# An attention adapter: value operands joined, set-up reordered, the tokens' maxima in shared banks

### Which function is being tuned?

```python
ca = ctx[:, 508:512, :]; enc = ctx[:, :508, :]          # 4 tokens, 508 keys
hs = mha(x @ Wq, enc @ Wk, enc @ Wv)                     # 256 queries, 8 heads of 20
ca_q1 = einsum('btc,th->bch', ca, Wq_ca)[:, linspace(0, 95, 256).astype(int64), :]
ca_hs1 = mha(ca_q1, x, x)                                # computed for its 96 distinct rows
ca_hs2 = mha(ca_hs1 @ Wq, ca @ Wk_ca, ca @ Wv_ca)        # 4 keys a head
x = (hs + ca_hs2) @ Wout + b_out + x
```

### Which lines change?

High and low parts of the values lie side by side in one bf16 tile: `v` has 20 high, 20 low columns and one of ones (`AW` = 41), and so has `xv` for the tokens' branch. Each product then takes two matmuls of 41 columns instead of three of 21, 20 and 21, and VectorE adds the two halves with a `reduce_sum` before it multiplies (`whole_v`, `whole_q`). ScalarE's and VectorE's rounding of the output weights moves behind slot 1, the rounding of the tokens (`split_tokens`) to `ct` in slot 0. `vt`, `g2` and `vo` move from slots 2, 2 and 3 to slots 4, 5 and 6, and their operands get memory of their own. The tokens' maxima take the shared banks, two heads at a time in four fills, where they took two fills of the two-bank maxima tile. The tokens' `xv` and `qs` come behind the second half of the weighing.

```diff
@@ -1199,7 +1199,7 @@
-AV = AD + 1
+AW = 2 * AD + 1
...
@@ -1344,16 +1344,16 @@
-        if g < 4:
+        if g < 8:
...
-                                         [("g2",), ("vt",)], [("vo",)])[g]]
+                                         [], [], [("vt",)], [("g2",)], [("vo",)], [])[g]]
...
+        if (p := pair(g, WEIGH)) is not None:
+            out += [(1, ("weigh", p, group)) for group in (2, 3)]
...
-        if (p := pair(g, WEIGH)) is not None:
-            out += [(1, ("weigh", p, group)) for group in (2, 3)]
-        add(1, "top", 1, 0)
-        add(1, "top", 2, 1)
+        for n in range(4):
+            add(1, "top", 1 + n // 2, n)
...
@@ -1362,7 +1362,7 @@
-    ELSEWHERE = ("weigh", "top", "qs", "s2", "p2", "xv")
+    ELSEWHERE = ("weigh", "qs", "s2", "p2", "xv")
...
@@ -1405,8 +1405,7 @@
-        v_h = [sb(f"v_h{j}", [P, KT, AH, AV], BF16) for j in two]
-        v_l = [sb(f"v_l{j}", [P, KT, AH, AD], F16) for j in two]
+        v = [sb(f"v{j}", [P, KT, AH, AW], BF16) for j in two]
...
@@ -1460,15 +1464,12 @@
-        raw_kca, raw_vca = temporary(CDIM, HID), temporary(CDIM, HID)
+        raw_kca = temporary(CDIM, HID)
...
-        qk = temporary(CDIM, AH, HID)
...
-        v2_t = temporary(P, 2, NB * HT)
...
-        c_t = temporary(CDIM, NB, HT)
...
@@ -1683,7 +1681,7 @@
-                            act.wait_ge(emptied, order.read(("vo",)))
+                            act.wait_ge(emptied, max(order.read(("qk", 3)), order.read(("ct",))))
...
@@ -1697,7 +1695,7 @@
-                            nc.scalar.copy(xv_h[:, :, :, 0:AD], tokens(key[1])).then_inc(xv_hi, 1)
+                            nc.scalar.copy(xv[:, :, :, 0:AD], tokens(key[1])).then_inc(xv_hi, 1)
...
@@ -1711,6 +1709,13 @@
+            def split_output():
+                act.wait_ge(out_in, OUT_LOADS * 16)
+                act.wait_ge(zeroed, 8)
+                nc.scalar.copy(wv_h[:, :, 0:AD], raw_v[:, :].rearrange("p (h d) -> p h d", d=AD)).then_inc(rounded, 1)
+                nc.scalar.copy(wo_h[:, :], raw_o[:, 0, :])
+                nc.scalar.copy(wo_s[:, :], raw_o[0:3 * HB, 1, :]).then_inc(rounded, 1)
...
@@ -1718,13 +1723,10 @@
-            act.wait_ge(out_in, OUT_LOADS * 16)
-            act.wait_ge(zeroed, 8)
-            nc.scalar.copy(wv_h[:, :, 0:AD], raw_v[:, :].rearrange("p (h d) -> p h d", d=AD)).then_inc(rounded, 1)
-            nc.scalar.copy(wo_h[:, :], raw_o[:, 0, :])
-            nc.scalar.copy(wo_s[:, :], raw_o[0:3 * HB, 1, :]).then_inc(rounded, 1)
...
+                if g == 1:
+                    split_output()
...
@@ -1765,8 +1767,8 @@
-                    nc.vector.tensor_tensor(v_l[j][:, rows, :, :], bank_[:, :].rearrange("p (c h d) -> p c h d", c=2, d=APAD)[:, :, :, 0:AD],
-                                            v_h[j][:, rows, :, 0:AD], ALU.subtract).then_inc(emptied, 1)
+                    nc.vector.tensor_tensor(v[j][:, rows, :, AD:2 * AD], bank_[:, :].rearrange("p (c h d) -> p c h d", c=2, d=APAD)[:, :, :, 0:AD],
+                                            v[j][:, rows, :, 0:AD], ALU.subtract).then_inc(emptied, 1)
...
@@ -1794,10 +1796,12 @@
-                    sums = bank_[0:CDIM, 0:AH * AV].rearrange("p (h d) -> p h d", d=AV)
-                    nc.vector.reciprocal(recip_q[:, :], sums[:, :, AD]).then_inc(recip_q_ready, 1)
-                    dve.wait_ge(recip_q_ready, b + 1)
-                    nc.vector.tensor_tensor(hs1[:, :].rearrange("p (h d) -> p h d", d=AD), sums[:, :, 0:AD],
+                    sums = bank_[0:CDIM, 0:AH * AW].rearrange("p (h d) -> p h d", d=AW)
+                    nc.vector.reciprocal(recip_q[:, :], sums[:, :, 2 * AD]).then_inc(recip_q_ready, 1)
+                    nc.vector.reduce_sum(whole_q[:, :, :], sums[:, :, 0:2 * AD].rearrange("p h (part d) -> p h d part", part=2),
+                                         AX.X).then_inc(recip_q_ready, 1)
+                    dve.wait_ge(recip_q_ready, b * 2 + 2)
+                    nc.vector.tensor_tensor(hs1[:, :].rearrange("p (h d) -> p h d", d=AD), whole_q[:, :, :],
...
@@ -1880,25 +1884,29 @@
+                        if key[0] == "ct":
+                            split_tokens()
...
-                            dve.wait_ge(top_filled, b * 2 + n + 1)
-                            nc.vector.reduce_max(top_q[:, CDIM + 4 * n:CDIM + 4 * n + 4],
-                                                 max_bank[0:CDIM, :].rearrange("p (h k) -> p h k", h=4), AX.X).then_inc(top_read, 1)
+                            dve.wait_ge(filled, order.filled(key))
+                            nc.vector.reduce_max(top_q[:, CDIM + 2 * n:CDIM + 2 * n + 2],
+                                                 shared[order.bank(key)][0:CDIM, :].rearrange("p (h k) -> p h k", h=2), AX.X).then_inc(emptied, 1)
...
-                    groups = pv_bank[:, 0:4 * AV]
-                    nc.vector.reciprocal(recip[:, :], groups.rearrange("p (g d) -> p g d", d=AV)[:, :, AD]).then_inc(recip_ready, 1)
-                    dve.wait_ge(recip_ready, p + 1)
+                    groups = pv_bank[:, 0:4 * AW].rearrange("p (g d) -> p g d", d=AW)
+                    nc.vector.reciprocal(recip[:, :], groups[:, :, 2 * AD]).then_inc(recip_ready, 1)
+                    nc.vector.reduce_sum(whole_v[:, :, :], groups[:, :, 0:2 * AD].rearrange("p g (part d) -> p g d part", part=2),
+                                         AX.X).then_inc(recip_ready, 1)
+                    dve.wait_ge(recip_ready, p * 2 + 2)
...
-                    nc.vector.tensor_tensor(out, groups.rearrange("p (h t d) -> p h t d", h=2, t=QT)[:, :, :, 0:AD],
+                    nc.vector.tensor_tensor(out, whole_v[:, :, :].rearrange("p (h t) d -> p h t d", h=2),
...
@@ -1907,9 +1915,8 @@
-            split_tokens()
...
-                if g == 1:
+                if g == 2:
...
@@ -2047,7 +2054,7 @@
-                    every = c_t.rearrange("p b r -> p (b r)")
+                    every = c_t[:, :, :].rearrange("p b r -> p (b r)")
...
@@ -2082,7 +2089,6 @@
-                    after(pe, top_read, extra_fills(g, 1))
...
@@ -2110,30 +2116,28 @@
-                head, at = p % APAIRS * 2 + h, group * AV
+                head, at = p % APAIRS * 2 + h, group * AW
...
-                    nc.tensor.matmul(pv_bank[:, at:at + AV], hi, v_h[j][rows, c, head, :], start=c == 0, stop=False)
-                    nc.tensor.matmul(pv_bank[:, at:at + AD], hi, v_l[j][rows, c, head, :], start=False, stop=False)
-                    mm = nc.tensor.matmul(pv_bank[:, at:at + AV], lo, v_h[j][rows, c, head, :], start=False, stop=c == KT - 1)
+                    nc.tensor.matmul(pv_bank[:, at:at + AW], hi, v[j][rows, c, head, :], start=c == 0, stop=False)
+                    mm = nc.tensor.matmul(pv_bank[:, at:at + AW], lo, v[j][rows, c, head, :], start=False, stop=c == KT - 1)
...
-            def top(g, b, n):
+            def top(b, n):
...
-                after(pe, top_read, b * 2 + n)
-                after(pe, max_read, issued(g, MAX))
-                for h in range(4):
-                    mm = nc.tensor.matmul(max_bank[0:CDIM, h * SEQ:(h + 1) * SEQ], c_m[j][0:3 * HT, 4 * n + h, :],
+                bank_ = claim(("top", b, n))
+                for h in two:
+                    mm = nc.tensor.matmul(bank_[0:CDIM, h * SEQ:(h + 1) * SEQ], c_m[j][0:3 * HT, 2 * n + h, :],
...
-                mm.then_inc(top_filled, 1)
+                mm.then_inc(filled, 1)
...
@@ -2152,13 +2156,12 @@
-                    n, out = 0, bank_[:, h * AV:(h + 1) * AV]
+                    out = bank_[:, h * AW:(h + 1) * AW]
...
-                        for lhs, rhs in ((hi, xv_h), (hi, xv_l), (probs_ql[:, t, cols], xv_h)):
-                            mm = nc.tensor.matmul(out, lhs, rhs[:, t, h, :], start=n == 0, stop=n == 3 * QT - 1)
-                            n += 1
+                        nc.tensor.matmul(out, hi, xv[:, t, h, :], start=t == 0, stop=False)
+                        mm = nc.tensor.matmul(out, probs_ql[:, t, cols], xv[:, t, h, :], start=False, stop=t == QT - 1)
...
```

More of the change, by code:

```diff
@@ L1419, in adapter @@
         recip = sb("recip", [P, 4], F32)
+        whole_v = sb("whole_v", [P, 4, AD], F32)
         attn_th = sb("attn_th", [P, SEQ], BF16)
@@ L1428, in adapter @@
         vo = sb("vo", [P, 2, HID], F32)
+        raw_vca = sb("raw_vca", [CDIM, HID], F32)
+        qk = sb("qk", [CDIM, AH, HID], F32)
+        c_t = sb("c_t", [CDIM, NB, HT], F32)
+        v2_t = sb("v2_t", [P, 2, NB * HT], F32)
         r_s = [sb(f"r_s{j}", [P, SEQ], F32R) for j in two]
@@ L1431, in adapter @@
         top_q = sb("top_q", [CDIM, P], F32)
-        xv_h = sb("xv_h", [P, QT, AH, AV], BF16)
-        xv_l = sb("xv_l", [P, QT, AH, AV], F16)
+        xv = sb("xv", [P, QT, AH, AW], BF16)
         probs_q = sb("probs_q", [P, QT, WIDE], F32)
@@ L1436, in adapter @@
         recip_q = sb("recip_q", [CDIM, AH], F32)
+        whole_q = sb("whole_q", [CDIM, AH, AD], F32)
         hs1 = sb("hs1", [CDIM, HID], F32)
@@ L1508, in adapter @@
         cm_ready = sem("cm_ready")
```

(19 more changed lines are left out.)

### What did one profiled run look like?

One profiled execution on the slowest core, in us unless ns is written; L12 is line 12 of the kernel. 1 busy time (PEld: TensorE's weight loads), 2 busy tenths in 40 slices (PEclk: granted clock), 3 DMA queues, 4 the chain that ended last, 5 costly groups with the idle time before them and its releaser, 6 DMA issues. The chain is left out here.

```text
span 1368.8 us, 39773 instructions
## 1 busy us (share of the span) xinstructions
PE 1269.4 (93%) x16892; PEld 1078.5 (79%) x16892; DVE 959.5 (70%) x1742; ACT 779.8 (57%) x1420; POOL 809.2 (59%) x866
## 2 busy tenths in 40 slices
PE   4998999985999999999889999999999999999598
PEld 3677777764889998999767888888888888887498
DVE  4578778844777777777556867676777777776376
ACT  2277666644656665665445656566665656554265
POOL 2078877656655554565525666565666656566455
PEclk9999999957999999999969999999999999999699
DMA  6001110002000000000010000000010000000000
GB/s 132 21 12 50 50 35 2 1 1 71 2 1 2 2 3 2 2 2 2 2 42 7 2 8 2 8 2 8 2 49 2 2 2 2 2 2 2 14 16 25
DMA packets 31993, 20.42 MB, mean 15 GB/s; under 512 B 21415, under 2 KB 30347, under 8 KB 31819
## 3 DMA queue, kind: packets, MB, share of 16 engines
q1 hardware_dynamic: 31819, 17.88, 5.1%
HBM read 16.56 MB, written 1.31 MB: 13 GB/s over the span
## 5 line engine op out<-in xcount | busy, mean ns | idle before, releaser
L530 POOL TENSOR_TENSOR cross_probs_l<-cross_probs 128x1024 f16<-128x1024 f32 x160 | 302.9, 1895 | 54.4 <-ACT cross_probs L614 54.4
L614 ACT ACTIVATE cross_probs<-cross_score 128x1024 f32<-128x1024 f32 x160 | 164.0, 1025 | 189.1 <-PE cross_score L844 189.1
L698 DVE TENSOR_REDUCE cross_top<-cross_max 128x2 f32<-128x1024 f32 x160 | 195.7, 1223 | 63.6 <-PE cross_max L818 63.6
L1615 POOL TENSOR_TENSOR ad_probs_l<-ad_probs 128x1024 f16<-128x1024 f32 x64 | 120.9, 1895 | 92.0 <-ACT ad_probs L1689 91.6
L530 POOL TENSOR_TENSOR self_probs_l<-self_probs 128x1024 f16<-128x1024 f32 x80 | 151.7, 1896 | 1.2 <-ACT self_probs L614 1.2
L864 PEld LDWEIGHTS cross_pv<-cross_v_h,cross_probs 128*128 128x128 bf16 x1280 | 116.7, 98 | 37.9 <-issue 26.8
L614 ACT ACTIVATE self_probs<-self_score 128x1024 f32<-128x1024 f32 x80 | 81.9, 1024 | 110.8 <-PE self_score L844 110.7
L864 PE MATMUL cross_pv<-cross_v_h,cross_probs 128*128 128x65 bf16 x1280 | 135.0, 196 | 6.0 <-POOL cross_probs_l L530 5.1
L865 PE MATMUL cross_pv<-cross_v_l,cross_probs 128*128 128x64 f16 x1280 | 133.7, 194 | 0.0
L866 PE MATMUL cross_pv<-cross_v_h,cross_probs_l 128*128 128x65 bf16 x1280 | 133.4, 193 | 0.0
L844 PE MATMUL cross_score<-cross_qk_h 64*128 64x256 f32 x640 | 120.4, 373 | 0.0
(11 more groups left out here) (439 smaller groups left out, 4788.8 us busy)
## 6 DMA issues: line engine op xcount, KB each, us to landing
ad_ctx_rows<-in_ctx SPq DMA_DIRECT2D x8, 192.0 KB, 2.8
cross_ctx_rows<-in_ctx SPq DMA_DIRECT2D x8, 192.0 KB, 2.6
sw_raw<-in_L_xattn_wq SPq DMA_DIRECT2D x2, 640.0 KB, 6.3
sw_raw<-in_L_xattn_wk SPq DMA_DIRECT2D x2, 640.0 KB, 4.7
sw_raw<-in_L_xattn_wv SPq DMA_DIRECT2D x2, 640.0 KB, 4.8
cw_raw<-in_L_xattn_wq SPq DMA_DIRECT2D x2, 640.0 KB, 5.2
lr_raw<-in_L_xattn_w_ff SPq DMA_DIRECT2D x2, 640.0 KB
out<-x_rows SPq DMA_DIRECT2D x8, 160.0 KB, 1.9
```

Of the source, the lines that this page charges most:

```text
L530: nc.gpsimd.tensor_tensor(probs_l[:, n % PR, :, :].rearrange("p j k -> p (j k)"), whole, whole.bitcast(BF16)[:, 1::2], ALU.subtract).then_ ...
L614: nc.scalar.activation(probs[:, n % PR, :, :].rearrange("p j k -> p (j k)"), score_bank[:, :], ACT.Exp, scale=SCALE).then_inc(exped, 1)
L698: nc.vector.reduce_max(out, scores, AX.X).then_inc(max_read, 1)
L1615: nc.gpsimd.tensor_tensor(probs_l[:, n % PR, :, :].rearrange("p j k -> p (j k)"), whole, whole.bitcast(BF16)[:, 1::2], ALU.subtract).then_ ...
```

### How fast was the old version?

| what | before |
|---|---|
| time, median of 3 | 1370.0 us (1367.2 to 1371.5) |
| profiled execution, its time and span | 1370.66 us, span 1368.8 us |
| busy share of the span: PE, DVE, ACT, POOL | 93%, 70%, 57%, 59% |
| weighing matmuls of the adapter, L2119 to L2121 | 3 x 512, the first at 70.5 us, the last at 301.6 us |
| DVE reduce of the tokens' maxima, L1890 | 96 x 1024 elements, 1.21 us each |
| DVE reduce of a pair's maxima, L1878 | 128 x 1016 elements, 1.21 us each |
| DVE multiply after weighing, L1901 | 128 x 80 elements, 0.24 us each |
| constant products on PE | g2 40.47 to 46.82 us, vt to 48.96 us, vo 56.67 to 59.83 us |

### Did it help?

| what | before | changed |
|---|---|---|
| median of 20 runs | 1369.89 us (1363.86 to 1372.35) | 1364.1 us (1356.23 to 1370.61) |
| profiled execution, span | 1368.8 us | 1360.8 us |
| busy share: PE, DVE, ACT, POOL | 93, 70, 57, 59% | 92, 72, 57, 59% |
| first maxima reduce of slot 2, of slot 7, of slot 33 | 36.19, 85.52, 280.53 us | 25.39, 65.31, 273.45 us |

What follows compares the result with a forecast made beforehand. TensorE was taken to set the adapter stage's pace, VectorE close behind and limiting the slot after the change. 1370 - 11 (start) - 2 (constant products) - 8 (steady part) = 1349 us, range 1332 to 1366.

Steps and rivals of the forecast that it cites:

- the start: Beginning of the kernel: the output weights' wait moves behind slot 1, so slot 2 begins at about 24 us; 11 us less.
- the constant products: g2, vt and vo, moved to slots 4 to 6, may run there at the faster matmul pace; 2 us gained.
- the slots: Steady part of the adapter stage: 640 fewer matmuls against added VectorE work; 8 us gained.
- its upper end: Slow end of the range, 1366 us: a head gain half lost again.
- TensorE's 16 us: Steady part: 512 weighing and 128 token matmuls go, 0.025 us each; half of the 16 us counted, 8 us.
- The rival: Slots: VectorE limits and pays its added 15 us, shared banks add 0.3 us waits; 1376 us, chance of slower 0.05.

### Why was the prediction wrong?

**The direction was right, the size was not.** Forecast were 21 us: 11 from the start, 2 from the constant products, 8 from the slots. Measured were 5.8 us (1369.89 to 1364.1). The set-up reordered alone gained 11.7 us, so the rest of the change cost some 6 us where it was to gain 8. The time itself lay inside the range of 1332 to 1366 us, but for another reason than its upper end named: an instruction that the prediction did not price cost 19.2 us, and without that cost the kernel took 1344.89 us, 4 below the forecast of 1349.

**The cause: a multiply that got both inputs from SBUF.** The sum of the high and low halves was written to SBUF, and the multiply behind it read it together with reciprocals that also lay in SBUF. Before, its first input was PSUM. VectorE's instruction then waits while GpSimd is in the middle of one of its own: 24 of the 40 multiplies began during a GpSimd instruction, and 22 of them were stretched, from 0.24 us up to 1.47 and from 0.32 up to 1.89 us. Each of the 22 ended 0.09 to 0.18 us behind the GpSimd instruction, and the 40 together took 25.4 us instead of 10.3. With nothing changed but the reciprocals' place, 4 and 8 columns of PSUM instead of SBUF, every multiply took 0.24 or 0.32 us again (24 of them still began during a GpSimd instruction) and the kernel took 1344.89 us, 19.2 us less than 1364.1. With the sums moved to PSUM and the reciprocals left in SBUF it took 1346.1 us, against 1364.5 us for the changed kernel beside it on the same chip. So it is the pair of SBUF inputs, not the reciprocal's place. The Trainium skill has this rule, in "SBUF — State Buffer": a VectorE instruction with two SBUF inputs contends with a GpSimd instruction that reads SBUF (section "Who interferes with whom"), and the one that comes second blocks until the first has ended (section "Summary: rules for kernel authors"). The traces agree, with the 22 ends at 0.09 to 0.18 us; VectorE was the second each time. A sum (`tensor_reduce`, one input) was never stretched: 0.28 to 0.30 us in all 32, 20 of which began during a GpSimd instruction.

**The step that failed: the price of what stands behind the sum.** The prediction added "a sum of 160 elements per slot, an estimated 0.3 us" and left the multiply at its old price. The estimate of the sum was right, 0.29 us. The missing term was the multiply's change of operand, 15.1 us on VectorE, which was already busy 84% of the time (33.70 of 40 us) and so had little room to hide it. The kernel before already had such an instruction, a small multiply of the tokens' branch with both inputs in SBUF (minimum, median and maximum in ns):

```profile
L1814 DVE TENSOR_TENSOR ad_p2n<-ad_p,ad_rec x8: 327/511/912, 95.0 to 300.0; 96x32 f32<-96x32 f32 x8
```

All 8 began during a GpSimd instruction and ended 0.04 to 0.05 us behind it. In the changed kernel the one of them that met no GpSimd instruction took 0.19 us. So the price could have been read before the change was made.

**The half of TensorE's 16 us came out by luck.** The prediction took 640 x 0.025 us of TensorE and counted half, 8 us. The spacing is right: matmuls of 41 columns issue every 0.025 us like those of 21 (0.18 us each, starts at 129.72, 129.75, 129.77 us in the kernel with the reciprocals in PSUM). The outcome looks right too: with three matmuls in place of two, and no sums, the changed kernel took 1353.57 us, and with two matmuls, sums and no collision 1344.89, 8.7 us less. But where both ran at 2.4 GHz the two were equally long: 50.29 and 50.39 us for slots 7 to 13, and 130.5 and 130.8 us for all 18 such slots. So at full clock the sums cancelled the fewer matmuls, and the difference between the two traces, 11.8 us over 26 slots, lies in the slots in which the clock of the one with three matmuls fell (its trace is of an execution of 1359.27 us). Even without sums (1335.64 us), the fewer matmuls gave an estimated 3.4 us over 26 slots at full clock, not the 13 us of 520 x 0.025: the premise that TensorE sets the pace of a slot does not hold at that clock.

**The start came as forecast, and kept less of its lead.** Slot 2 began 12.0 us earlier (11 forecast). The moved constant products, put at 2 us, gave more at first: slot 7, behind them, began 20.2 us earlier. One reason shows in the pair of maxima matmuls, which drops from 0.79 to 0.50 us at 33.65 us in the changed kernel and at 68.89 us in the kernel before. But the set-up's part alone was worth 11.7 us in the end (1369.47 to 1357.79), against 13 for both terms. In a trace of it, of an execution of 1362.2 us, slots 7 to 33, with the same work as before, took 202.2 us instead of 195.0, at a mean granted clock of 0.89 instead of 0.95, and the same time as before in the 16 slots at 2.4 GHz in both. TensorE was at 1.2 GHz for longer; what made the clock fall more often there is not settled.

**The rival, half right.** It had VectorE as the limit with its added work paid in full, and waits of 0.3 us a slot from the three shared banks, in sum 1376 us (1370 - 13 + 15 + 9.3 gives 1381, so its sum was off as well). The banks did not come true: with them and the new set-up, but with three matmuls, the kernel took 1353.57 us, against 1357.79 for the set-up alone. VectorE's added work did cost time: the sums 9.3 us and the collisions 19.2 us.

**How the 19.2 us arise from 15.1.** Slots 7 to 33 took 208.1 and 208.5 us in two traces of the changed kernel and 188.1 and 188.4 us in the two kernels without the pair of inputs. In the 18 slots that ran wholly at 2.4 GHz both in the changed kernel and with the reciprocals in PSUM, the difference was 129.8 - 124.9 = 4.9 us, an estimated 7.0 us over 26 slots. The other 15.2 us lie in the 8 slots in which the changed kernel's clock fell: 0.92 on the mean in both traces with the collisions and 1.00 in both without. The kernels with three matmuls and no collision also had 0.89 to 0.95, so a fall of the clock has other causes too. And single executions with the same mean clock over the whole kernel, 0.957 to 0.959, still lie 10 to 18 us apart (1356.2 to 1363.3 against 1345.6 to 1346.4 us). So it is shown that the pair of SBUF inputs costs the 19 us. How much of it goes through the clock, and why the clock falls with the collisions, stays open.

### What carries over to other kernels?

When an instruction is put in front of another on VectorE, price the second one again: ask where each of its inputs now lies. Where GpSimd is busy reading SBUF (here it is busy 59% of the span), keep one input of every two-input VectorE instruction in PSUM if a few columns of the bank are free; here that was a change of place worth 19 us, three times the whole change's gain. In a trace, a wide gap between median and maximum of one instruction shape is the sign to look for, and the ends of the long ones name the engine that held them. Here the kernel before already had one such line. And compare two kernels' stretches where the granted clock is the same before giving a gain to the work that was saved.

### What did the runs show of the hardware?

A stretched multiply ends 0.04 to 0.05 us behind the GpSimd instruction if it has 32 elements a partition, about 0.10 us if it has 80 and 0.18 us if it has 160, less than the 0.19, 0.24 and 0.32 us that it takes alone: this looks as if only the passage of its elements were left when it is let in. It is held for the rest of GpSimd's instruction, whatever its own length: the longest here, 1.89 us, was a 0.32 us multiply that began 1.19 us into a 2.90 us instruction.

The granted clock differed between kernels whose TensorE instructions were the same. With a few reciprocals in another place it was 1.00 instead of 0.92 in slots 7 to 33, at 163.3 and 177.0 us of PE busy time. Where the changed kernel ran at 1.2 GHz from 99.60 to 113.30 us, the three slots from the 10th to the 13th took 30.3 us, collisions included, against 22.4 us in the kernel with the reciprocals in PSUM.
